# Side work of the attention loops at other key tiles, expert-row scatters spaced out, and four buffers in place of two for the experts' results and destinations

### Which function is being tuned?

```python
x = L0_attn_x                                    # 2048 tokens x 128
x = x + 0.5 * _L0_ffn_ref(_layernorm(x), ...)    # gates by softmax over 8, p > 0.3
x = x + _L0_attn_ref(_layernorm(x), ...)         # 16 heads of 8
x = x + 0.5 * _L0_ffn_ref(_layernorm(x), ...)
x = x + 0.5 * _L1_ffn_ref(_layernorm(x), ...)    # routed
x = x + _L1_attn_ref(_layernorm(x), ...)         # 16 heads of 8, rope
x = x + 0.5 * _L1_ffn_ref(_layernorm(x), ...)    # routed

def _L1_ffn_ref(x, ...):                         # E=32, G=8, K=4, H=256
    ...
    _, top_group_idx = jax.lax.top_k(group_scores, n_top_groups)
    ...
    top_scores, top_idx = jax.lax.top_k(masked, K)
    gates = jax.nn.softmax(top_scores, axis=-1)
    ...
    buf = jnp.zeros((E + 1, capacity, d), xf.dtype).at[e_s, p_s].set(xf[tok])[:E]
    h = jax.nn.silu(jnp.einsum('ecd,edh->ech', buf, wg)) * jnp.einsum('ecd,edh->ech', buf, wu)
    out_e = jnp.einsum('ech,ehd->ecd', h, wd)
    gathered = out_e[flat_e, jnp.minimum(pos, capacity - 1)]
    contrib = gathered * (flat_g * keep.astype(xf.dtype))[:, None]
    routed = jnp.zeros_like(xf).at[tok].add(contrib)
    return (shared + routed).reshape(b, s, d)
```

### What does the change do?

The pieces of side work are given to TensorE at other tile numbers. VectorE copies a turned chunk before the next eviction in place of after it, and the lengths of the tokens are worked out in the routing, after the copy. GpSimd waits, before each of the 16 scatters of the chunks 0 to 2, for a number of exponentials: in the chunks 0 and 1 three key tiles apart, in chunk 2 one tile apart. The results of the experts (OB), their destinations (DST, DI) and the semaphores of their scatters are four in place of two; the first eight experts stand outside the counted loop on VectorE and ScalarE, for eight in place of four experts.

```diff
@@ -42,6 +42,7 @@
 PERIOD = QUADS * NT
 RSLOT = 3
 STEPS = 2 * NT
+FIRST_SCATTER_FFN, FIRST_SCATTER, SCATTER_EVERY = 47, 33, 3
 ZW = 1088
 NORM_EPS = 1e-6
 
@@ -226,8 +227,8 @@
         o += 4 * CAP
         SIL = RB[:, o:o + 2 * CAP].rearrange("p (k n) -> p k n", k=2)
         o += 2 * CAP
-        OB = RB[:, o:o + 2 * BUF].rearrange("p (b c d) -> p b c d", b=2, c=RT)
-        assert o + 2 * BUF <= 4 * NTOK
+        OB = RB[:, o:o + RING * BUF].rearrange("p (b c d) -> p b c d", b=RING, c=RT)
+        assert o + RING * BUF <= 4 * NTOK
 
         S40 = WR[:, 0:NT * (NG + NE)].rearrange("p (t e) -> p t e", t=NT)
         MSK = WR[:, 640:1152]
@@ -246,8 +247,8 @@
         UNUSED = WR[:, 1792:1792 + NE * RT]
         HITS = WR[:, 1888:1888 + NE * RT]
         HIT = sb("HIT", [P, RT, TOPK])
-        DST = sb("DST", [P, 2, RT])
-        DI = sb("DI", [P, 2, RT], U32)
+        DST = sb("DST", [P, RING, RT])
+        DI = sb("DI", [P, RING, RT], U32)
         XD = nc.dram_tensor("expert_rows", (ROWS, PW), F32, kind="Internal").ap()
         YD = nc.dram_tensor("weighted_terms", (NTOK * TOPK, P), F32, kind="Internal").ap()
 
@@ -297,7 +298,7 @@
         LQ = [sem(f"lq{q}") for q in range(QUADS)]
         LX = [sem(f"lx{r}") for r in range(RING)]
         LW = [sem(f"lw{r}") for r in range(RING)]
-        SO = [sem(f"so{b}") for b in range(2)]
+        SO = [sem(f"so{b}") for b in range(RING)]
         GA = [sem(f"ga{g}") for g in range(NT // GT)]
 
         block = ctx.enter_context(nc.Block())
@@ -435,8 +436,8 @@
                         sp.wait_ge(s.down, e + 1)
                         load_weights(e + RING, r)
 
-                for b in range(2):
-                    sp.wait_ge(SO[b], 16 * RT * NE // 2 * turns)
+                for b in range(RING):
+                    sp.wait_ge(SO[b], 16 * RT * NE // RING * turns)
                 sp.wait_ge(s.hidden, 2 * NE)
                 sp.wait_ge(s.down, NE)
                 sp.wait_ge(s.destinations, NE)
@@ -495,15 +496,20 @@
                 s = MS[i]
                 if i == 3:
                     pool.wait_ge(SET.fill, 32)
+                first = {3: FIRST_SCATTER_FFN, 5: FIRST_SCATTER}[i]
                 for j in range(NT * TOPK):
-                    if j % (TPC * TOPK) == 0:
-                        pool.wait_ge(DS.slots, j // (TPC * TOPK) + (1 if i == 3 else NCH + 1))
+                    c, n = j // (TPC * TOPK), j % (TPC * TOPK)
+                    if n == 0:
+                        pool.wait_ge(DS.slots, c + (1 if i == 3 else NCH + 1))
+                    if c < NCH - 1:
+                        pool.wait_ge(AS[1 if i == 3 else 4].exps,
+                                     2 * (PERIOD * (c + 1) + first + n * (SCATTER_EVERY if c < NCH - 2 else 1)))
                     nc.gpsimd.indirect_dma_start(XD, bass.IndirectOffsetOnAxis(srow[:, j:j + 1], 0), XNW[:, j // TOPK, :],
                                                  None, bounds_check=ROWS - 1, oob_is_err=False).then_inc(s.scattered, 16)
-                with pool.Fori(0, NE // 2) as u:
-                    for b in range(2):
-                        pool.wait_ge(s.destinations, 2 * u + (b + 1))
-                        pool.wait_ge(s.results, 2 * u + (b + 1))
+                with pool.Fori(0, NE // RING) as u:
+                    for b in range(RING):
+                        pool.wait_ge(s.destinations, RING * u + (b + 1))
+                        pool.wait_ge(s.results, RING * u + (b + 1))
                         pool.sem_inc(s.go, 1)
                         for c in range(RT):
                             n_ = P if c < RT - 1 else TAIL
@@ -774,22 +780,27 @@
                     c, q = it // QUADS - 1, it % QUADS
                     if it == QUADS - 1:
                         route_setup()
-                    if it % QUADS == QUADS - 1:
-                        after_attention(i, it // QUADS)
+                    if q == QUADS - 1:
+                        after_attention(i, c + 1)
                         if rope:
-                            before_routing(i, it // QUADS)
+                            before_routing(c + 1)
+                            take_turned(i, c + 1)
+                        else:
+                            take_ffn_turned(c + 1)
                     elif c >= 0 and q == 0:
                         if rope:
-                            turn_and_route(i, c)
+                            route(i, c)
                         else:
-                            second_ffn(i, c)
-                            before_routing(i, c)
+                            second_ffn(c)
+                            before_routing(c)
+                            take_turned(i, c)
                     elif c >= 0 and q == 1 and not rope:
-                        turn_and_route(i, c)
+                        route(i, c)
                 if not rope:
-                    second_ffn(i, NCH - 1)
-                    before_routing(i, NCH - 1)
-                turn_and_route(i, NCH - 1)
+                    second_ffn(NCH - 1)
+                    before_routing(NCH - 1)
+                    take_turned(i, NCH - 1)
+                route(i, NCH - 1)
 
             def route_setup():
 
@@ -804,11 +815,13 @@
                 if i == 1:
                     chunk_norm(c, XNC, SF.normed)
 
-            def second_ffn(i, c):
-
-                ts_ = slice(TPC * c, TPC * c + TPC)
+            def take_ffn_turned(c):
                 dve.wait_ge(SF.in_psum, c + 1)
                 nc.vector.tensor_copy(XNT[:, c * CH:c * CH + CH], PS[:, SIDE, :]).then_inc(SF.turned, 1)
+
+            def second_ffn(c):
+
+                ts_ = slice(TPC * c, TPC * c + TPC)
                 lg = PS[:, SIDE, 0:TPC * E0].rearrange("p (t e) -> p t e", e=E0)
                 ge, pp, ov = (FF[:, k, :].rearrange("p (t e) -> p t e", e=E0) for k in range(3))
                 shape = [P, TPC, E0]
@@ -838,22 +851,24 @@
                     last.then_inc(FS.banks_free, 1)
                 dve.wait_ge(FS.banks_free, NT // 2 + 2 * c + 2)
 
-            def before_routing(i, c):
+            def before_routing(c):
+
+                chunk_norm(c, XN[:, TPC * c:TPC * c + TPC, :], DS.normed)
+
+            def token_lengths(c):
 
                 ts_ = slice(TPC * c, TPC * c + TPC)
-                chunk_norm(c, XN[:, ts_, :], DS.normed)
                 link(nc.vector.scalar_tensor_tensor(out=sm[:, 3, ts_], in0=mv[:, ts_, 1], scalar=float(P), in1=sm[:, 2, ts_],
                                                     op0=ALU.mult, op1=ALU.mult))
                 link(nc.vector.tensor_tensor(sm[:, 5, ts_], sm[:, 3, ts_], sm[:, 2, ts_], ALU.mult))
                 inverse_root(sm[:, 6, ts_], sm[:, 5, ts_])
                 link(nc.vector.tensor_scalar(sm[:, 6, ts_], sm[:, 6, ts_], 1e12, None, ALU.min))
 
-            def turn_and_route(i, c):
+            def take_turned(i, c):
 
                 done = NCH if i == 4 else 0
                 dve.wait_ge(DS.in_psum, done + c + 1)
                 nc.vector.tensor_copy(XNT[:, c * CH:c * CH + CH], PS[:, SIDE, :]).then_inc(DS.turned, 1)
-                route(i, c)
 
             W = NG + NE
             HN = TPC
@@ -883,6 +898,7 @@
                     link(nc.vector.tensor_tensor(dst, iota.unsqueeze(1).unsqueeze(1).to_broadcast(shape),
                                                  ixf[:, :, 0:TOPK].unsqueeze(3).to_broadcast(shape), ALU.is_equal))
 
+                token_lengths(c)
                 dve.wait_ge(DS.logits, done + c + 1)
                 link(nc.vector.tensor_tensor(sc, PS[:, SIDE, 0:HN * W].rearrange("p (t e) -> p t e", t=HN),
                                              sm[:, 6, ts_].unsqueeze(2).to_broadcast([P, HN, W]), ALU.mult))
@@ -979,11 +995,11 @@
                     dve.wait_ge(s.turned, e + 1)
                     nc.vector.tensor_copy(XET[:, b, :], PS[:, b, 0:CAP]).then_inc(s.rows_taken, 1)
 
-                def destinations(e, r, first=False):
-
-                    b = r % 2
-                    if not first:
-                        dve.wait_ge(SO[b], 16 * RT * (e // 2 + sent))
+                def destinations(e, r, used):
+
+                    b = r
+                    if used is not None:
+                        dve.wait_ge(SO[b], 16 * RT * (used + sent))
                     nc.vector.scalar_tensor_tensor(
                         out=HIT[:, :, :], in0=XE[:, r, :, P:P + TOPK], scalar=CST[:, bass.ds(C_I32 + e, 1)],
                         in1=XE[:, r, :, P + TOPK:PW], op0=ALU.is_equal, op1=ALU.mult).then_inc(s.dest_chain, 1)
@@ -992,7 +1008,7 @@
                     dve.wait_ge(s.dest_chain, 2 * e + 2)
                     nc.vector.tensor_tensor(DI[:, b, :], DST[:, b, :], UNUSED[:, bass.ds(RT * e, RT)], ALU.add).then_inc(s.destinations, 1)
 
-                sent = 0 if i == 3 else NE // 2
+                sent = 0 if i == 3 else NE // RING
 
                 def hidden(e, b, first=False):
                     for m in range(2):
@@ -1002,18 +1018,18 @@
```

(66 more changed lines are left out.)

### What does the profiler show before the change?

The page is one execution under the profiler, slowest core; times in us unless marked ns, Lnnn a source line. Parts: engine busy times, 40 slices in busy tenths (PEclk is TensorE's granted clock), DMA queues, the critical chain, the costliest instruction groups (busy, mean ns, idle before and its releaser), DMA issues.

```text
span 1777.6 us, 23282 instructions
## 1 busy us (share of the span) xinstructions
PE 1386.8 (78%) x8564; PEld 514.4 (29%) x8564; DVE 653.4 (37%) x1906; ACT 1099.0 (62%) x1401; POOL 310.8 (17%) x326
## 2 busy tenths in 40 slices
PE   6659999799799765888725699979969979488881
PEld 5221122122122123666513111211211211266661
DVE  6711224325325335333368021431431431633334
ACT  1449999799799731222203699979969979112220
POOL 0000000300300303355500000030030030035552
PEclk9769999899899876999958799989989989799996
DMA  6392000000000000444333900000000000025443
GB/s 229 111 235 79 1 1 1 26 1 1 26 1 1 17 0 10 109 136 140 110 120 79 238 9 1 1 26 1 1 25 1 1 16 2 3 66 148 134 123 127
DMA packets 99899, 104.77 MB, mean 59 GB/s; under 512 B 13705, under 2 KB 84439, under 8 KB 99552
## 3 DMA queue, kind: packets, MB, share of 16 engines
q1 hardware_dynamic: 89280, 88.11, 17.5%
q0 software_dynamic: 10240, 13.31, 2.2%
q10 hardware_dynamic: 288, 2.10, 0.3%
HBM read 65.35 MB, written 44.11 MB: 62 GB/s over the span
## 4 chain that ended last, share of the span: by engine, by line
ACT 38%; PE 31%; DVE 14%; issue 6%; another core or an unknown queue 5%; DMA 3%; SPq 2%; POOL 1%; POOLq 0%; DVEq 0%; ACTq 0%
ACT RB L1152 37%; PE PS L1351 8%; PE PS L1530 6%; PE PS L1340 5%; PE PS L1542 3%; DVE X L1023 2%; PE PS L1367 2%; PE PS L1519 1%; DMA weighted_terms<-RB,DI 1%; SPq L347 1%; PE PS L1492 1%; DMA Qt<-q_parts 1%; PE PS L1257 1%; PE PS L1502 1%
## 5 line engine op out<-in xcount | busy, mean ns | idle before, releaser
L1152 ACT ACTIVATE RB<-PS 128x1024 f32<-128x1024 f32 x1024 | 948.7, 1288 | 137.7 <-PE PS L1340 74.3
L1351 PE MATMUL PS<-RB,VQ 128*9 128x512 f32 x4096 | 555.9, 616 | 15.9 <-DVE RA L764 14.8
L1340 PE MATMUL PS<-Qt,Kt 50*128 50x512 bf16 x2048 | 385.5, 398 | 142.9 <-ACT RB L1152 46.9
L501 POOL DMA_INDIRECT expert_rows<-RA,gsl x128 | 124.9, 976 | 1263.1 <-DVE gsl L938 901.4
L1340 PEld LDWEIGHTS PS<-Qt,Kt 50*128 50x128 bf16 x2048 | 88.9, 93 | 671.0 <-ACT RB L1152 590.5
L764 DVE COPY RA<-PS 128x512 f32<-128x512 f32 x32 | 22.1, 691 | 524.4 <-PE PS L1351 524.2
L510 POOL DMA_INDIRECT weighted_terms<-RB,DI x192 | 182.9, 952 | 175.5 <-issue 123.8
L1530 PE MATMUL PS<-RB,WRING 128*128 128x320 f32 x512 | 158.5, 450 | 32.4 <-DVE RB L1002 17.7
L1177 ACT ACTIVATE RB<-PS 128x320 f32<-128x320 f32 x128 | 55.1, 437 | 169.3 <-PE PS L1530 116.8
L1530 PEld LDWEIGHTS PS<-RB,WRING 128*128 128x128 f32 x512 | 91.8, 190 | 72.3 <-DVE RB L1002 23.3
L1351 PEld LDWEIGHTS PS<-RB,VQ 128*9 128x9 f32 x4096 | 61.0, 88 | 168.4 <-issue 141.2
(11 more groups left out here) (227 smaller groups left out, 887.8 us busy)
## 6 DMA issues: line engine op xcount, KB each, us to landing
RB<-expert_rows SPq DMA_DIRECT2D x64, 204.0 KB
WRING<-in_L_ffn_wg_dram SPq DMA_DIRECT2D x64, 128.0 KB
WRING<-in_L_ffn_wu_dram SPq DMA_DIRECT2D x64, 128.0 KB
WRING<-in_L_ffn_wd_dram SPq DMA_DIRECT2D x64, 128.0 KB
RB<-weighted_terms SPq DMA_DIRECT2D x16, 512.0 KB, 7.3
expert_rows<-Z SPq DMA_DIRECT2D x1, 6528.0 KB, 20.1
Qt<-q_parts SPq DMA_DIRECT2D x32, 200.0 KB
Kt<-k_parts SPq DMA_DIRECT2D x32, 192.0 KB
```

Of the source, the lines that this page charges most:

```text
L501: nc.gpsimd.indirect_dma_start(XD, bass.IndirectOffsetOnAxis(srow[:, j:j + 1], 0), XNW[:, j // TOPK, :], None, bounds_check=ROWS - 1, oob_ ...
L1152: nc.scalar.activation(PR[:, n % PRING, :], PS[:, slot:slot + 2, :].rearrange("p a b -> p (a b)"), ACT.Exp).then_inc(s.exps, 1)
L1340: last = nc.tensor.matmul(PS[:, 2 * (n % RSLOT) + side, :], Kt[r0:r0 + Q_ROWS, 2 * q + p, P * kt:P * kt + P], Qt[r0:r0 + Q_ROWS, NCH * q + ...
L1351: last = nc.tensor.matmul(PS[32 * j:32 * j + VW, ACC, :], VQ[:, kt, 4 * (it % QUADS) + j, :], PR[:, (2 * m + j // 2) % PRING, CH * (j % 2) ...
```

### What were the times without the change?

| what | value |
|---|---|
| time, median of 3 (lowest to highest) | 1777.97 us (1774.7 to 1786.14) |
| the profiled execution, its span | 1780.77 us, 1777.6 us |
| busy: TensorE, ScalarE, VectorE, GpSimd | 1386.8, 1099.0, 653.4, 310.8 us |
| exponentials of both attentions (L1152) | 1024, 948.7 us |
| scatters of rows (L501), of results (L510) | 128 at 976 ns, 192 at 952 ns |
| mean granted clock of TensorE | 0.895 |

### What did the forecast say?

ScalarE's exponentials, stalled in scatter bursts, were taken to pace the attention loops, and waits for earlier scatters of a buffer the expert loops. 1778 - 37 - 34 = 1707 us; 1703 us was expected, 1677 to 1738.

### Did it help?

Faster: a run takes 5.5% less time than it did.

The changed kernel takes 1678.5 us (median; 1674.54 to 1684.19) against 1777.7 us, a ratio of 0.9445 with an interval of 0.9425 to 0.9464. It is 99 us faster.

What follows compares the result with a forecast made beforehand.

Steps and rivals of the forecast that it cites:

- its two halves: The two touched stages: attention loops, forecast to gain 37 us, and expert loops, forecast to gain 34 us.
- the attention loops: Both attention loops: 43 us back from spacing the row scatters, less 6 us charged for side work, 37 us gained.
- the expert loops: Both expert loops: four buffers end the wait for older scatters, TensorE sets the pace; 17 us per loop, 34 in all.
- the side work: Attention loops: keeps its spacing except VectorE's copy of the turned chunk before an eviction; 1 us per chunk, 6 charged.
- something remote: Bursts of row scatters in the attention loops: ScalarE stands up to 6.06 us on it, then TensorE waits for ScalarE.
- the size of a burst: Attention loops: each burst of 16 back-to-back row scatters loses 10 us, 60 us for the six.
- the shares: Attention bursts: nine tenths of 40 us back for four widely spaced, a third of 20 us for two at one per tile.

### Why was the prediction right on the whole, and wrong in its two halves?

The time before was 1777.7 us and the time after is 1678.5 us; 1703 us was forecast, with a range of 1677 to 1738. The sum of the prediction's terms gave 1707 us. The direction held, and the range by 1.5 us. Two terms were wrong in opposite directions: the attention loops gave 86.6 us where 37 were forecast, the expert loops 4.5 where 34 were; another 4.5 us came from the rest of the kernel, which the forecast left out. That the range held owes something to luck: with the attention loops' real gain beside its own figure for the expert loops, the sum would have been 1657 us, below the range.

**Main cause.** The spacing of the row scatters. Six times per run, in a chunk's side work, GpSimd issued 16 indirect scatters at one per 1.27 us. On one chip the changed kernel took 1747.85 us with the spacing alone undone and 1673.72 us with one scatter per step of the attention loop. The attention loops of the first were 73.6 us longer than those of the second, and 74.4 us longer than the changed kernel's. On another chip the kernel before took 1782.01 us and with the spacing alone added 1705.94 us, 0.9564 of it, with attention loops 73.6 us shorter. The new tile numbers of the side work gave 13.0 us in the attention loops beside the spacing.

**The mechanism.** The prediction said that inside a burst ScalarE stands on something remote, a releaser that the profile cannot name, and that this is what the spacing takes away. That was right. In the kernel before, the longest wait in the second burst ends at 484.71 us, and the last scores that TensorE made before it are recorded as done at 479.55 us, 5.2 us earlier. The longest wait of all six bursts is one of 8.21 us in the second attention:

```profile
478.94 0.61 PE L1340 MATMUL PS<-Qt,Kt 50*128 50x512 bf16 x2
...
484.71 3.77 ACT L1152 ACTIVATE RB<-PS 128x1024 f32<-128x1024 f32 x4 [6.06 <-remote]
485.79 0.10 PEld L1340 LDWEIGHTS PS<-Qt,Kt 50*128 50x128 bf16 x2 [6.75 <-ACT RB L1152]
...
1332.86 3.77 ACT L1152 ACTIVATE RB<-PS 128x1024 f32<-128x1024 f32 x4 [8.21 <-remote]
```

TensorE, which waits for ScalarE, goes on at 485.79 us, 1.08 us after these exponentials start, and one of them takes 1.02 us: its wait ends without delay. The runs add what the delay depends on. With a chunk's scatters 1.83 us apart (in the first attention after four at about 1.3 us) nothing was left of the waits, so it is not each scatter that costs. With each scatter split in two of half the rows, still issued as fast as GpSimd can, one wait grew to 19.42 us and a burst cost 36.0 us in place of 12.4, though fewer rows left per us than at the spacing that cost nothing; the kernel took 1899.86 us. So it goes by the number of scatters per us and not by rows or bytes. The DMA engines were busy for only 0.14 of the time in a burst of the kernel before. What exactly is held up was not isolated. What the traces show is that waits for TensorE's instructions are the ones that end late: ScalarE's in the bursts, and those of VectorE, ScalarE and SyncE at one moment in the expert loops.

The Trainium skill, "DMA: Bandwidth & Descriptors", section "Why a DMA increments its semaphore by 16 and not by 1", says that a DMA which GpSimd issues has all 16 engines add one to its semaphore, whatever its shape. The split of the scatters agrees with that as far as it goes: half the rows did not make a scatter cheaper. That it is these semaphore writes that get in the way is a guess; no run here shows it.

**First step that failed: the size of a burst and of what is left.** A burst was put at 10 us, 60 for six; it is 12.4 us, 74 for six. Nine tenths were counted back for the four bursts spaced widely. For the two whose scatters come once per key tile (a step of the attention loop, 1.83 us) only a third was counted back, on the thought that 1.83 us is not much more than 1.27. All of it came back. With every chunk so spaced the attention loops took 487.5 and 482.1 us, against 486.7 and 482.1 with one scatter in three key tiles for the chunks 0 and 1. So 43 us were forecast where 74 came; with the right size of a burst and the same shares it would have been 53, so the shares are the larger part of the miss.

**Second: the side work.** VectorE's copy of a transposed chunk ahead of an eviction was charged 6 us, the moves of the pieces to other tile numbers nothing. Together they gained 13.0 us beside the spacing. Without the spacing they were measured only with the four buffers, 13.0 us for both on one chip.

**Third, and the largest error of reading: the expert loops.** The prediction said that a pair of experts takes 9.64 us and more because destinations and results wait for the scatters of their buffer's last use, that GpSimd needs only 3.82 us per expert, and that with four buffers TensorE's 4.39 us would set the pace. The wait for the buffer did vanish, and the pair was no shorter, 10.07 us: VectorE's wait for a buffer became a wait of 4.53 us on something remote. It had been only the last of two waits, and taking it away gave little. With the third result scatter of each expert left out, all loads kept, the pace went to 4.39 us at once, the loops to 148.0 and 145.4 us (150 was forecast) and the kernel to 1638.87 us. So the number of result scatters held these loops: three per expert left one per 1.59 to 1.70 us in seven kernels, above GpSimd's 1.27 us. The sign is the same as in the bursts, waits on something remote, and these waits vanish with the third scatter. That it is the same hindrance is concluded from this sign; no run tests it. On one chip the kernel with two buffers took 1681.81 us and one with four 1673.72 us, with 332.9 and 324.0 us for both expert loops: some 8 us, not 34. The sign was in the trace of the kernel before. ScalarE's copies of the results waited 53.2 us in all on "remote", the same name as inside the bursts, and the prediction did not use it:

```profile
L1185 ACT COPY RB<-PS 128x256 f32<-128x256 f32 x64 | 23.8, 372 | 100.1 <-remote 53.2
```

### What carries over to other kernels?

Where GpSimd issues many indirect DMAs beside a loop that lives on short waits between engines, don't send them back to back: tie each to the progress of the loop. Halving their size at the same pace of issue made things worse here, so don't split them. An idle time whose releaser is "remote" or unknown on several engines at the same moment is a sign of this, and more buffers cured little of it here (8 us of some 340); count the scatters per us there. Before pricing the removal of a wait, ask what would end next if that wait were gone, and take the same hindrance seen elsewhere in the trace as the first candidate.

### What did the runs show of the hardware that was not expected?

- Bursts of 16 indirect scatters of GpSimd at one per 1.27 us delayed ScalarE in its waits for TensorE by 3 to 8.2 us at a time, with the first short waits after four to seven scatters. At one per 1.83 us, after four at about 1.3 us in the first attention, nothing was delayed.
- The delay goes by the scatter: a burst of 32 scatters of 64 rows, one per 1.21 us, cost 36.0 us with one wait of 19.42 us; a burst of 16 of 128 rows cost 12.4 us with a longest wait of 6.04 us in the one shown.
- An expert loop with three scatters per expert ran at 5.03 us per expert, with two at 4.39 us, with GpSimd idle for 2.83 us at a stretch in every 10.07 in the first case. VectorE, ScalarE and SyncE, all waiting for TensorE, went on within 0.1 us of each other there.
- The stalls also took the granted clock down, to a mean of 0.70 over a burst of 28 us in which TensorE was busy for 18.69 us, where 25 us around the first scatters of the spaced kernel show 1.00.
